# Attention with row sums divided out before the value product, the value product made per query tile, and the output projection turned

## What was changed

The query tiles still run from 0 to 7, the scores still use two bank pairs, and the ring still has four banks. The row sum is inverted per unit, and ScalarE multiplies the probabilities by it in place (`weigh`) before they are turned. The value product is made per unit, two units late, with 128 columns per matmul. The output projection is turned: the integer weights, exact in one float32r part, are the stationary factor, the context's low and high parts are the moving one with 512 columns, and VectorE adds each product, times a scale per output row that already holds the gate, to a turned sum `sumT`. After the last head `sumT` is turned back and added to x. GpSimd no longer makes output weights; ScalarE makes them in one instruction per head. The projections of q are made half a head earlier.

```diff
--- before.py
+++ after.py
...
-    def q_partial(h, i):
-        return (("q", h + 1, i // TPH), i % TPH) if h < LAST_HEAD else None
-    def kv_partial(h, i):
-        g, w = h // REP0, h % REP0 * NT + i
+    def q_partials(h, p):
+        due = [(h + 1, 1)] if p < TPH else [(h + 2, 0)]
+        if h == 0 and p < TPH:
+            due = [(1, 0), (1, 1)]
+        return [(("q", n, b), p % TPH) for n, b in due if n <= LAST_HEAD]
+    def outputs_due(h, p):
+        return [(h - 1, p - 1), (h - 1, p)] if h > 0 and p % 2 else []
...
     partials = [(key, k) for key in FIRST_KEYS for k in kts]
-    uses = [("part", key, k) for key, k in partials] + [("vt", 0, b) for b in halves]
+    uses = [("part", key, k) for key, k in partials] + [("vt", 0, b) for b in halves] + [("so",)]
     for u, (h, i) in enumerate(units):
-        if h > 0:
-            uses.append(("o", h - 1, i))
-        for partial in (q_partial(h, i), kv_partial(h, i)):
-            if partial:
-                partials.append(partial)
-                uses.append(("part", *partial))
-        if v_turn(h, i):
-            uses.append(("vt", *v_turn(h, i)))
-        if values_due(h, i):
-            uses.append(("pv", *values_due(h, i)))
+        p = u % NT
+        for partial in q_partials(h, p) + kv_partials(h, p):
+            partials.append(partial)
+            uses.append(("part", *partial))
+        uses += [("o", *output) for output in outputs_due(h, p)]
+        if v_turn(h, p):
+            uses.append(("vt", *v_turn(h, p)))
+        if u > 1:
+            uses.append(("pv", *units[u - 2]))
         if u > 0:
             uses += [("t", *piece) for piece in pieces_of(*units[u - 1])]
-    uses += [("t", *piece) for piece in pieces_of(LAST_HEAD, NT - 1)]
-    uses += [("o", LAST_HEAD, t) for t in range(TPH)] + [("pv", LAST_HEAD, 1)] + [("o", LAST_HEAD, t) for t in range(TPH, NT)]
+    first_half, second_half = range(TPH), range(TPH, NT)
+    uses += [("pv", *units[-2])] + [("t", *piece) for piece in pieces_of(*units[-1])]
+    uses += [("o", LAST_HEAD, n) for n in first_half] + [("pv", *units[-1])] + [("x", t) for t in first_half]
+    uses += [("o", LAST_HEAD, n) for n in second_half] + [("x", t) for t in second_half]
...
+        def make_wo(act, h):
...
+            nc.scalar.activation(wo[:, h % 2, :], raw_o[:, :], ACT.Copy, bias=-ZERO_POINT).then_inc(wo_made.sem, 1)
...
-        wo = pair("wo", [P, 2, D])
-        shifted, weight = sb("shifted", [P, D]), sb("weight", [P, D])
+        wo, sumT = sb("wo", [P, 2, D], F32R), sb("sumT", [P, KT, S])
...
-        probsT = [sb(f"probsT{b}", [P, TPH * (b + 1), HALF]) for b in halves]
-        ctxT = pair("ctxT", [P, S])
+        scale_rows_o = probs[0:NH0, 2, 0:D]
+        probsT = sb("probsT", [P, 2, NT, P])
+        ctxT = pair("ctxT", [P, 2, S])
...
-            def make_o(h):
...
             def turn(key):
                 rope(pool, pool, "pool", key, pool_roped)
                 pool.wait_ge(*roped(key))
-            pool.wait_ge(rope_in, 48)
+            pool.wait_ge(tables_in, 64)
+            pool.tensor_tensor(scale_rows_o, scale_rows_o, mem.gate[0:NH0, 0, :], ALU.mult).then_inc(drawn.sem, 1)
+            pool.memset(sumT[:, :, :], 0.0).then_inc(drawn.sem, 1)
+            pool.wait_ge(*drawn.of("sum"))
...
             def turn_probs(u):
                 h, i = units[u]
-                pe.wait_ge(*exped.of((h, i)))
+                pe.wait_ge(*weighed.of((h, i)))
                 for piece in pieces_of(h, i):
                     c, use = piece[2], ("t", *piece)
                     wait_bank(use)
@@ -685,29 +686,48 @@
                         last = nc.tensor.transpose(bank(use)[:, tile(j - c * TPH)], probs[:, u % 3, tile(j)], mem.ident[:, :])
                     last.then_inc(filled.sem, 1)
-            def values(h, b):
-                g, use = h // REP0, ("pv", h, b)
+            def values(u):
+                h, i = units[u]
+                g, use = h // REP0, ("pv", h, i)
                 wait_bank(use)
-                if h % REP0 == 0:
-                    pe.wait_ge(*v_taken.of((g, b)))
-                pe.wait_ge(*turned_out.of((h, TPH * (b + 1) - 1, b)))
...
-                for j in range(keys):
-                    first = max(0, j - TPH * b) * P
-                    last = nc.tensor.matmul(bank(use)[:, first:HALF], v[:, g % 2, j, :], probsT[b][:, j, first:HALF],
-                                            start=(j == 0), stop=(j == keys - 1))
+                if h % REP0 == 0 and i % TPH == 0:
+                    pe.wait_ge(*v_taken.of((g, i // TPH)))
+                pe.wait_ge(*turned_out.of(pieces_of(h, i)[-1]))
+                for j in range(i + 1):
+                    last = nc.tensor.matmul(bank(use)[:, 0:P], v[:, g % 2, j, :], probsT[:, u % 2, j, :],
+                                            start=(j == 0), stop=(j == i))
                 last.then_inc(filled.sem, 1)
-            def output(h, t):
-                use = ("o", h, t)
-                if t % TPH == 0:
-                    pe.wait_ge(*ctx_lo.of((h, t // TPH)))
-                if t == 0:
-                    pe.wait_ge(*o_made.of((h, "lo")))
+            def output(h, n):
+                (b, j), use = divmod(n, KT), ("o", h, n)
+                if j == 0:
+                    pe.wait_ge(*ctx_lo.of((h, b * TPH + TPH - 1)))
+                if n == 0:
+                    pe.wait_ge(*wo_made.of(h))
                 wait_bank(use)
-                split_products(nc.tensor, bank(use)[:, :], [part[:, tile(t)] for part in ctxT],
-                               [part[:, h % 2, :] for part in wo], True, True).then_inc(filled.sem, 1)
+                w = wo[:, h % 2, tile(j)]
+                nc.tensor.matmul(bank(use)[:, :], w, ctxT[1][:, h % 2, half(b)], start=True, stop=False)
+                nc.tensor.matmul(bank(use)[:, :], w, ctxT[0][:, h % 2, half(b)], start=False, stop=True).then_inc(filled.sem, 1)
+            def turn_scale_o():
+                use = ("so",)
+                pe.wait_ge(*drawn.of("scale_o"))
+                wait_bank(use)
+                for j in kts:
+                    last = nc.tensor.transpose(bank(use)[:, j * NH0:(j + 1) * NH0], scale_rows_o[:, tile(j)],
+                                               mem.ident[0:NH0, 0:NH0])
+                last.then_inc(filled.sem, 1)
+            def turn_sum(t):
+                use = ("x", t)
+                pe.wait_ge(*added.of((LAST_HEAD, t // TPH * KT + KT - 1)))
+                wait_bank(use)
+                for j in kts:
+                    last = nc.tensor.transpose(bank(use)[:, tile(j)], sumT[:, j, tile(t)], mem.ident[:, :])
+                last.then_inc(filled.sem, 1)
...
             for u, (h, i) in enumerate(units):
+                p = u % NT
                 if u + 1 < len(units):
                     scores(u + 1)
-                if h > 0:
-                    output(h - 1, i)
-                if q_partial(h, i):
-                    partial(*q_partial(h, i))
-                if kv_partial(h, i):
-                    partial(*kv_partial(h, i))
-                if v_turn(h, i):
-                    turn_v(*v_turn(h, i))
-                if values_due(h, i):
-                    values(*values_due(h, i))
+                for due in q_partials(h, p) + kv_partials(h, p):
+                    partial(*due)
+                for due in outputs_due(h, p):
+                    output(*due)
+                if v_turn(h, p):
+                    turn_v(*v_turn(h, p))
+                if u > 1:
+                    values(u - 2)
                 if u > 0:
                     turn_probs(u - 1)
+            values(len(units) - 2)
             turn_probs(len(units) - 1)
-            for t in range(TPH):
-                output(LAST_HEAD, t)
-            values(LAST_HEAD, 1)
-            for t in range(TPH, NT):
-                output(LAST_HEAD, t)
+            for n in first_half:
+                output(LAST_HEAD, n)
+            values(len(units) - 1)
+            for t in first_half:
+                turn_sum(t)
+            for n in second_half:
+                output(LAST_HEAD, n)
+            for t in second_half:
+                turn_sum(t)
...
-            def invert(h):
-                dve.wait_ge(*exped.of((h, NT - 1)))
-                nc.vector.reciprocal(row_inv[:, h % 2, :], row_sum[:, h % 2, :]).then_inc(inverted.sem, 1)
-                dve.wait_ge(*inverted.of(h))
-            def add_output(h, t):
-                use = ("o", h, t)
+            def invert(u):
+                h, i = units[u]
+                dve.wait_ge(*exped.of((h, i)))
+                nc.vector.reciprocal(row_inv[:, h % 2, i:i + 1], row_sum[:, h % 2, i:i + 1]).then_inc(inverted.sem, 1)
+            def add_output(h, n):
+                (b, j), use = divmod(n, KT), ("o", h, n)
+                total = sumT[:, j, half(b)]
                 dve.wait_ge(*filled.of(use))
```

(161 more changed lines are left out.)

44 lines of the change are left out of this document (21 added, 23 removed).

## What the kernel has to compute

```python
def _dequant_matmul(x, qw, scales):
    w = (qw.astype(jnp.float32) - ZERO) * jnp.repeat(scales, GS, axis=0)   # ZERO = 8, GS = 128
    return x @ w

q = _dequant_matmul(hidden_states, qw_q, scales_q).reshape(b, s, NH, HD).transpose(0, 2, 1, 3)
k = _dequant_matmul(hidden_states, qw_k, scales_k).reshape(b, s, NKV, HD).transpose(0, 2, 1, 3)
v = _dequant_matmul(hidden_states, qw_v, scales_v).reshape(b, s, NKV, HD).transpose(0, 2, 1, 3)
q = _apply_rope(q, cos, sin)
k = _apply_rope(k, cos, sin)
scores = jnp.einsum('bhqd,bhkd->bhqk', q, k) / math.sqrt(HD)
scores = jnp.where(causal[None, None], scores, jnp.finfo(scores.dtype).min)
attn = jax.nn.softmax(scores.astype(jnp.float32), axis=-1)
ctx = jnp.einsum('bhqk,bhkd->bhqd', attn, v)
ctx = ctx.transpose(0, 2, 1, 3).reshape(b, s, NH * HD)
return _dequant_matmul(ctx, qw_o, scales_o)
...
x = x + ga * attention(h)      # ga: one gate per output column
```

## Baseline

| what | us |
|---|---|
| median of 3 timed runs | 1865.25 |
| lowest and highest of them | 1859.18, 1865.29 |
| the profiled execution | 1857.97 |
| its span in the profile | 1856.2 |
| PE busy in the span | 1716.5 |
| DVE busy in the span | 1162.7 |
| ACT busy in the span | 808.8 |
| POOL busy in the span | 886.9 |

### Its profile

One profiled execution on the slowest core, in us unless ns is written; L12 is line 12 of the kernel. 1 busy time (PEld: TensorE's weight loads), 2 busy tenths in 40 slices (PEclk: granted clock), 3 DMA queues, 4 the chain that ended last, 5 costly groups with the idle time before them and its releaser, 6 DMA issues. The chain is left out here.

```text
span 1856.2 us, 24749 instructions
## 1 busy us (share of the span) xinstructions
PE 1716.5 (92%) x8775; PEld 1251.9 (67%) x8775; DVE 1162.7 (63%) x2506; ACT 808.8 (44%) x1780; POOL 886.9 (48%) x786
## 2 busy tenths in 40 slices
PE   5699999999999999999999599998859999999778
PEld 3477777777777777777777388876735555554557
DVE  6866666666666666666655833345787766774475
ACT  3445454555545454555554211100315666667221
POOL 1687697786877968769673400000352222211200
PEclk9899999999999999999999799998869999999989
DMA  5111101011010101010100321103100000000021
GB/s 189 34 35 29 35 18 46 18 46 31 22 46 18 46 18 35 24 34 18 35 12 1 117 68 52 31 1 122 59 0 1 1 1 1 1 1 1 29 44 46
DMA packets 75315, 63.36 MB, mean 34 GB/s; under 512 B 23470, under 2 KB 53358, under 8 KB 75194
## 3 DMA queue, kind: packets, MB, share of 16 engines
q1 hardware_dynamic: 75194, 61.79, 11.1%
HBM read 59.68 MB, written 2.10 MB: 33 GB/s over the span
## 5 line engine op out<-in xcount | busy, mean ns | idle before, releaser
L844 ACT ACTIVATE a_probs<-psum,a_neg_max 128x128 f32<-128x128 f32 (+7 forms) x256 | 190.2, 743 | 240.3 <-DVE a_neg_max L768 240.0
L768 DVE CUSTOM_DVE_ANT_0 psum<-psum,a_keys_allowed 128x128 f32<-128x128 f32 (+7 forms) x256 | 195.1, 762 | 110.4 <-PE psum L77 110.1
L698 PE MATMUL psum<-a_probsT,a_v 128*128 128x512 f32 (+3 forms) x768 | 258.4, 486 | 0.2 <-ACT a_probsT L855 0.2
L698 PEld LDWEIGHTS psum<-a_probsT,a_v 128*128 128x128 f32 x768 | 144.6, 190 | 117.3 <-issue 91.8
L1717 ACT ACTIVATE a_probsT<-psum 128x512 f32<-128x512 f32 (+3 forms) x384 | 174.3, 497 | 86.5 <-PE psum L1554 62.6
L780 DVE SCALAR_TENSOR_TENSOR x<-psum,a_row_inv,x 128x512 f32<-128x512 f32 x256 | 191.0, 748 | 16.9 <-PE psum L77 10.7
L785 DVE TENSOR_TENSOR a_ctxT_lo<-psum,a_ctxT_hi 128x512 fp32r<-128x512 f32 x64 | 44.3, 692 | 216.0 <-ACT a_ctxT_hi L861 216.0
L855 ACT COPY a_probsT<-psum 128x512 f32<-128x512 f32 (+3 forms) x384 | 170.9, 484 | 9.8 <-PE psum L685 9.8
L685 PE MATMUL psum<-ident,a_probs 128*128 128x128 f32 x1152 | 171.6, 273 | 0.4 <-ACT a_probsT L855 0.4
L685 PEld LDWEIGHTS psum<-ident,a_probs 128*128 128x128 f32 x1152 | 138.7, 140 | 32.6 <-DVE x L780 4.7
L558 POOL TENSOR_TENSOR a_turned_pool<-a_q_sum,a_sine 64x512 f32<-64x512 f32 x62 | 79.9, 1288 | 167.0 <-DVE a_q_sum L754 165.9
(11 more groups left out here) (303 smaller groups left out, 4107.2 us busy)
## 6 DMA issues: line engine op xcount, KB each, us to landing
a_raw_q<-in_L_attn_qw_q SPq DMA_DIRECT2D x32, 256.0 KB, 4.1
a_raw_o<-in_L_attn_qw_o SPq DMA_DIRECT2D x32, 256.0 KB, 2.6
a_raw_scale_o<-in_L_attn_scales_o SPq DMA_DIRECT2D x32, 256.0 KB, 3.8
mod1b_w<-in_L_wmod SPq DMA_DIRECT2D x4, 1024.0 KB, 11.6
mod0a_w<-in_L_wmod SPq DMA_DIRECT2D x3, 1024.0 KB, 10.5
mod0b_w<-in_L_wmod SPq DMA_DIRECT2D x3, 1024.0 KB, 6.3
f_raw<-in_L_ffn_down_w SPq DMA_DIRECT2D x10, 256.0 KB, 3.1
f_raw<-in_L_ffn_gate_w SPq DMA_DIRECT2D x10, 256.0 KB, 3.3
```

The lines of the kernel that those rows point to most:

```text
L698: last = nc.tensor.matmul(bank(use)[:, first:HALF], v[:, g % 2, j, :], probsT[b][:, j, first:HALF], start=(j == 0), stop=(j == keys - 1))
L768: nc.vector.tensor_tensor_reduce(out=scores, in0=scores, in1=keys_allowed[:, S - (i + 1) * P:S], scale=-1.0, scalar=-MASKED, op0=ALU.add, ...
L844: nc.scalar.activation(probs[:, u % 3, 0:(i + 1) * P], score[u % 2][:, 0:(i + 1) * P], ACT.Exp, bias=neg_max[:, h % 2, i:i + 1], scale=-1. ...
```

## Forecast, written ahead of the run

TensorE was taken to set the pace, busy for all 860 us: 59 - 6 - 6 - 13 = 34 us less, from 1865 to about 1830 us, with 1804 to 1868 holding it 8 times in 10.

## Timing with the edit

The edit saved 2.3% of the run time.

The change makes the kernel faster: 1821.56 us (median of 4 runs, 1819.76 to 1821.93) against 1865.03 us (median of 4, 1859.18 to 1865.29), a ratio of 0.9772 with a 95% interval of 0.9752 to 0.9793. That is 43.5 us less; the forecast was 35 us less, 1830 us.

What follows compares the result with a forecast made beforehand.

Steps and rivals of the forecast that it cites:

- the third product of the output projection: Output projection on TensorE: two products per tile instead of three, 0.23 us each, removing 59 us, all on the path.
- TensorE as the pace setter: From 140 to 1000 us TensorE is busy for all 860 us at full clock, so its own work sets the time.
- The price of short value passes: Value product per head: 72 passes of 128 columns cost 7.9 to 9.3 us against 8.0; 0.2 more, 6 in all.
- The way to a slower kernel: Short value passes held by weight loads, 10.1 to 13.7 us per head; about 1885 us; slower overall given 0.14.
- The allowance of 13 us for waits on ScalarE and on the ring: Added scalings in units with short TensorE work, and five ring banks per unit instead of 4.25: 0.4 us per head.
- ScalarE's load: 256 added scalings of 0.74 us take ScalarE from 2.1 to about 3.0 us of a unit of about 3.8.
- The ends: Start and end of the attention: about 4 us for turning the sum back, about 2 for zeroing and the scales' turn.
- the turn back of the sum and its wait: At the end of the attention, turning the sum back, with its waits, adds about 4 us.
- The 2 us for zeroing the sum and turning the scales: At the start, the sum's zeroing and the scales' turn add about 2 us.

## Review

### Why the prediction was right, and where terms were off

**The main cause is the third product of the output projection, and that was the forecast's main term.** The integer weights are exact in one float32r part, so a product takes two passes of 512 columns in place of three, 256 passes fewer at 0.23 us, 59 us. With only that product left out of the kernel before, the time fell by 43.5 us (ratio 0.9759, 0.9743 to 0.9776), as much as with the whole change (0.9772, 0.9752 to 0.9793). With a third pass put back into the changed kernel it rose by 57 us, to 1.0077 of the kernel before: without the missing pass there is no gain at all.

**TensorE as the pace setter: right, with one reserve.** It was busy for all 860 us of the middle before the change, and for 818.8 of 820 us after it. But a matmul's row of 0.39 us outlasts the next start at 0.23 us, so gaps under 0.16 us do not lower that share. The weight loads of the kernel before show 4.5 us of short waits for VectorE's add of the output tile, from 140 to 940 us.

**The price of short value passes: right in kind, 4 us too low.** The forecast took 6 us for 72 passes of 128 columns per head in place of 24 wider ones. Made alone in the old kernel they cost 10 us (ratio 1.0054, 1.0037 to 1.0071), or 0.28 us per head in the trace, 9 in all. A pass starts every 0.112 us, as the turns of that width do. What was off is the price of the old passes: the forecast used the 5.75 us of a row that includes the last pass's tail, where the next instruction starts after 5.59 us.

**The way to a slower kernel, weight loads at 140 or 190 ns per pass: refuted.** The row of a load of v shows 192 ns, but loads start every 112 ns. For this the Trainium skill, "TensorE: Matmul & The Clock Gate", section "LDWEIGHTS (loading the stationary operand)", gives a load time of the column count divided by 1.2 in ns, an estimate of 107 ns for 128 columns; the measured 112 ns per load and pass is close to it, and the 192 ns of the row is not.

**The allowance of 13 us for waits on ScalarE and on the ring: this is the term that was most mis-sized.** The forecast gave each head 0.4 us of waits, because the scaling takes ScalarE to some 80% of the time and units with short TensorE work might not cover it. In the middle of the attention (the mean of heads 4 to 27 of the trace) there is none of it. With the scaling taken out the time was 1821.75 us, and a middle head took the same 28.09 us; with the scaling's load doubled, ScalarE was busy for 90% of the time and a head took 28.14. That ScalarE makes up in long units what it loses in short ones is a likely reason, but no run shows it. ScalarE's load was also set too high: 444 of 860 us is 1.9 us of a unit before the change, not 2.1, and it measured 2.7 after it, not 3.0.

**In the middle the kernel gained more than the passes.** A head there went from 29.96 to 28.09 us, 1.87 less. The missing passes give 1.84 and the short ones cost 0.28, which would leave 28.40. About half of the other 0.31 us is in the turns of the probabilities, as many as before, which went from 3.43 to 3.29 us per head; in the old order their second half waited for VectorE's add of the output tile.

**What the forecast did not see is where a wait does arise.** Leaving out the product in the old order makes that wait longer: VectorE's add of the output tile comes after a maximum of 1.23 us, and the turns need that tile's bank. A new one joins it, up to 0.4 us per head on a weight load: a projection piece waits for VectorE's addition of the last k or v piece. A head takes 28.52 us where the passes give 28.12. VectorE was busy for only 66% of that time; its place in the order made the wait, not its load. With the short passes as well, the old order takes 28.81 us where the changed kernel takes 28.09. So the rest of the change removes 0.72 us per head, and its costs in the first and the last heads take most of that back (ratios 0.9783 and 0.9772, whose intervals overlap). Which part does this, the spread value product, the outputs in pairs, the earlier q pieces or GpSimd's and VectorE's changed work, was not separated.

**The ends: 6 us forecast, more than twice that measured.** The first head takes 10.2 us more. Some 3 us of that is work moved there: four more q pieces at 0.46 us, and 30 value passes at 0.112 us in place of 8 wide ones at 0.27. Another 4.2 us is a wait that was not foreseen: a q piece of the head after next needs a sum that GpSimd is still rotating. After these 4 us without a matmul the granted clock fell to 0.50, 1.2 GHz, for about 3 us, which cost some 1.5 us more, an estimate from the passes of that stretch (eight value passes took 2.02 us in place of 1.05). The last head with what follows it takes 3.2 us more; from its last score pass on it is 3.8, with the turn back of the sum and its wait, as forecast (4). In the three heads before it the saving is 1.3 us each in place of 1.87, and this is not the scaling's doing, as without it they take the same 79.4 us (79.5 with it); what holds them was not separated. The 2 us for zeroing the sum and turning the scales are not shown by any run: the first scores started 1.6 us later in the changed kernel (73.72 and 72.14), but also 1.5 us later in the kernel before without the low weights' product, which has the old start (73.63), and not at all later in the changed kernel without the scaling (72.10).

In sum the attention takes 41.4 us less by the trace: 50.8 in the heads 1 to 27 and 4.0 in the three behind them, less 10.2 and 3.2 at the ends. The medians say 43.5, with an interval of 39 to 46. The forecast had 1.24 us per head in the middle, 33.5 in those 27 heads, and so was 17 too low there; at the ends it was some 10 too favourable. That the forecast of 35 came as near as it did is in part luck: two misses of opposite sign.

### What to carry to other kernels

When one factor is exact in a single part, a split product needs one pass fewer; where TensorE is busy without a gap, each pass left out is worth up to its distance between starts. But taking work off the pacing engine can make the old order of the others too tight: eight passes were worth 1.44 us per head in the old order and 1.81 in the new one. Read the cost of a pass or an instruction as the distance between starts, not as the mean duration of its row. A side engine's busy share alone does not tell whether it holds the pace: VectorE at 66% cost 0.4 us per head, ScalarE at 90% cost 0.05. Look also at what the weight loads wait for, which a TensorE busy share of 100% can hide. And price the first and the last heads by themselves.

### What the runs showed of the hardware

- Weight loads of 128 x 128 show 142 to 192 ns each and still start every 112 ns, together with a matmul pass of 128 columns: 52 such passes took 5.97 us, their loads 6.01. The Trainium skill, "TensorE: Matmul & The Clock Gate", section "LDWEIGHTS (loading the stationary operand)", has 107 ns by its formula, an estimate that fits.
- The same value product costs 10 us more in 2304 passes of 128 columns than in 768 of up to 512, 6.6 ns per added pass.
- ScalarE was busy for 90% of the time from 200 to 840 us with TensorE at 100%, and a head took 28.14 us in place of the 28.09 that it took with ScalarE at 78%.
- After 4 us without a matmul TensorE was granted 0.50 of its clock for about 3 us: eight passes of 128 columns took 2.02 us in place of 1.05.
